# The query projection of a cross attention as seven block products, and the attention run in two halves of the tokens

## The edit

The queries of a task, four heads of 128 columns over 512 tokens, are a product of a 2 x 2 arrangement of blocks with another. They were four products of 128 x 512 outputs (each four steps of 128 in depth). They become seven block products in Strassen's way (each four matmuls of 256 columns), whose sums are put together in QT by VectorE; the last three are rotated out of QT, no longer out of PSUM. Sums of the weight blocks and of the input blocks are made on GpSimd. To have room for the input sums, the stage runs in two halves: the first two groups of tokens through all eight sets of weights, then the other two, with 1,024 tokens of the context in the buffer at a time; weights are loaded 16 times instead of 8, the output weights apart. The place of B, behind T, is as it was.

```diff
-PARTS = {CROSS0: [[("q", 0)], [("k", 0)], [("q", 1), ("q", 2), ("q", 3), ("v", 0)]],
+PARTS = {CROSS0: [[("q", 0), ("q", 1), ("q", 2)], [("k", 0)],
+                  [("q", 3), ("q", 4), ("q", 5), ("q", 6), ("v", 0)]],
...
-STAGES = [(0, HD16, 1), (1, CROSS0, 8), (2, "ffn0", FSETS), (3, HD16, 1), (4, CROSS1, 8), (5, "ffn1", FSETS)]
+STAGES = [(0, HD16, 1), (1, CROSS0, 16), (2, "ffn0", FSETS), (3, HD16, 1), (4, CROSS1, 8), (5, "ffn1", FSETS)]
...
+            elif what == "q":
+                readers = (("act",), ("dve",), ("act", "dve"), ("dve",), ("dve",), ("dve",), ("dve",))[i]
...
+            elif kind == CROSS0:
+                tasks[stage] = [Task(stage=stage, kind=kind, group=2 * half + t, sub=s, wset=wset + 8 * half + s,
+                                     last_set=s == 7, first=(half == 0 and s == 0 and t == 0))
+                                for half in range(2) for s in range(8) for t in range(2)]
...
+        def q_part(c, h):
+
+            return QT[:, 4 * h:4 * h + 4, 2 * c:2 * c + 2, :]
+
+        Q_DONE = {2: (0, 0), 4: (1, 1), 5: (1, 0), 6: (0, 1)}
...
         def _(pool):
+                        if what == "q" and i != 2:
+                            pool.wait_ge(s_qswap, n + i - 3)
+                        else:
+                            pool.wait_ge(by_act["pp"], u.act)
...
+                        pool.tensor_tensor(sw, sw, sinv, ALU.mult).then_inc(s_swsin, 1)
                         pool.wait_ge(s_swsin, r + 1)
+                        if what == "q" and i != 2:
+                            pool.wait_ge(s_qcos, n + i - 3)
...
+                        pool.tensor_tensor(dst, dst, sw, ALU.add).then_inc(s_rope, 1)
...
         def _(act):
+                        if task.kind == CROSS0 and what == "q" and i in (4, 5, 6):
+                            act.wait_ge(by_dve["pp"], u.dve)
+                            act.wait_ge(s_rope, r - 1)
+                            src = q_part(*Q_DONE[i])
+                            sw = SW[:, r % 2, :].rearrange("p (b j s) -> p b j s", b=4, j=2)
+                            act.activation(sw[0:64], src[64:P], ACT.Copy)
+                            act.activation(sw[64:P], src[0:64], ACT.Copy).then_inc(s_qswap, 1)
+                            continue
...
         def _(dve):
+                    def times_cos(i):
+                        part = q_part(*Q_DONE[i])
+                        dve.wait_ge(s_qswap, 3 * (task.n - cross0_first) + i - 3)
+                        dve.tensor_tensor(part, part, half_table(cosT, task.group, Q_DONE[i][1]), ALU.mult).then_inc(s_qcos, 1)
...
+                        if task.kind == CROSS0 and what == "q" and i != 2:
+                            c21, c12, c22 = q_part(1, 0), q_part(0, 1), q_part(1, 1)
+                            dst, other = {1: (c12, c21), 3: (c22, c12), 4: (c22, c22), 5: (c21, c12), 6: (c12, c12)}[i]
+                            dve.wait_ge(full["pp"], u.n + 1)
...
+                            dve.tensor_tensor(dst, other, block_of(ps[:, :]), ALU.add).then_inc(by_dve["pp"], 1)
+                            if i >= 5:
+                                times_cos(i - 1)
+                            if i == 6:
+                                times_cos(6)
+                            continue
...
         def _(pe):
+                        pairs = ((a11, b11), (s[1], t[:, 1]), (a12, b21), (s[2], t[:, 2]), (s[0], t[:, 0]),
+                                 (a22, t[:, 3]), (s[3], b22))
...
+                            a, b = pairs[i]
+                            fresh = i not in (2, 5, 6)
+                            for j in range(2):
+                                for c in range(2):
+                                    ins = pe.matmul(ps[:, j * 256:(j + 1) * 256], a[:, c, j * P:(j + 1) * P], b[:, c, :],
+                                                    start=fresh and j == 0 and c == 0, stop=True, skip_group_check=True)
```

More of the change, by code:

```diff
@@ L196, in project @@
             rope = None
-            if task.kind == CROSS0 and what != "v":
+            if task.kind == CROSS0 and (what == "k" or what == "q" and i in (2, 4, 5, 6)):
                 rope = self.ropes
@@ L371, in build @@
                 self.finish_norm()
+            if n == 2:
+                self.turn_norms(0)
             self.turn_norms(1)
@@ L716, in w1_blocks, with q_sums, q_blocks, cross_sums @@
             return [w1[:, 2 * r:2 * r + 2, c * P:(c + 1) * P] for c in range(2) for r in range(2)]
+        def q_sums(n):
+            if n == 0:
+                return [SUM[:, k] for k in range(4)]
+            flat = (VR[:, 0, 512:1024], VR[:, 1, 512:1024], PT[:, 1, 0:512], PT[:, 1, 512:1024])
+            return [b.rearrange("p (c n) -> p c n", c=2) for b in flat]
+        def q_blocks(wq):
+            return [wq[:, 2 * r:2 * r + 2, c * 256:(c + 1) * 256] for c in range(2) for r in range(2)]
+        def cross_sums(group):
+            at = 2 * GT + group % 2 * GT
+            return HT[:, :, at:at + GT].rearrange("p k (c n) -> p k c n", c=2)
+        def q_part(c, h):
+            return QT[:, 4 * h:4 * h + 4, 2 * c:2 * c + 2, :]
+        Q_DONE = {2: (0, 0), 4: (1, 1), 5: (1, 0), 6: (0, 1)}
         def held_of(group):
-            buf = VB[:, group, :] if group < 2 else VR[:, group - 2, 512:1024]
+            buf = VB[:, group % 2, :]
             return buf.rearrange("p (i n) -> p i n", i=2)
@@ L786, in decoder_kernel @@
         s_osw = sem("output_weight_sums_ready")
+        s_wo = [sem("output_weights_even_loaded"), sem("output_weights_odd_loaded")]
+        s_qsum = sem("query_weight_sums_ready")
+        s_xbs = sem("cross_input_block_sums_ready")
+        s_qswap = sem("query_block_halves_swapped")
+        s_qcos = sem("query_block_times_cos")
         s_held = sem("held_sum_added")
@@ L813, in set_kind @@
                 if w < sets:
-                    return stage, kind, w % 4 if kind == CROSS1 else w
+                    return stage, kind, w % 4 if kind == CROSS1 else w % 8 if kind == CROSS0 else w
                 w -= sets
@@ L822, in decoder_kernel @@
             _, kind, sub = set_kind(w)
-            parts = 2 + (sub < 3) + (sub % 2 == 0) if kind == CROSS1 else 2 if kind == "ffn0" else 4 if w else 6
+            parts = (2 + (sub < 3) + (sub % 2 == 0) if kind == CROSS1 else 2 if kind == "ffn0"
+                     else 3 if kind == CROSS0 else 4 if w else 6)
             dma_count[w % 2] += 16 * parts
             loaded[w] = dma_count[w % 2]
+        cross0_sets = [w for w in range(n_sets) if set_kind(w)[1] == CROSS0]
+        first_set = cross0_sets[0]
+        hd_tasks = [t for t in cross_tasks if t.stage == 0]
         stage3 = [t for t in cross_tasks if t.stage == 3]
@@ L834, in blocked, with half_table, block_of @@
             return ap.rearrange("p (g k) -> p g k", g=n)
+        def half_table(table, group, h):
+            at = group * GT + h * 256
+            return blocked(table[:, at:at + 256], 4).unsqueeze(2).to_broadcast([P, 4, 2, SEQ])
+        def block_of(ps):
+            return ps.rearrange("p (j b s) -> p b j s", j=2, b=4)
         def read(eng, ring, *uses):
@@ L878, in _, with load_set @@
                 sp.dma_start(dst, consts[name]).then_inc(s_const, 16)
-            def load_set(w):
+            def load_set(w, output=False):
                 stage, kind, sub = set_kind(w)
@@ L895, in load_set @@
                     width, head = 512, P
+                    s_o = s_wo[w % 2]
+                    if output:
+                        sp.dma_start(o, do[sub * width:(sub + 1) * width, :].rearrange("(j p) n -> p j n", p=P)).then_inc(s_o, 16)
+                        return
                 else:
@@ L907, in load_set @@
                 sp.dma_start(v, dv[:, sub * head:(sub + 1) * head].rearrange("(c p) n -> p c n", p=P)).then_inc(s, 16)
-                sp.dma_start(o, do[sub * width:(sub + 1) * width, :].rearrange("(j p) n -> p j n", p=P)).then_inc(s, 16)
+                if kind != CROSS0:
+                    sp.dma_start(o, do[sub * width:(sub + 1) * width, :].rearrange("(j p) n -> p j n", p=P)).then_inc(s, 16)
             def load_codes(m):
@@ L968, in _ @@
                     load_set(1)
+                    load_set(1, output=True)
+                if st.kind == "MASK":
+                    sp.wait_ge(full["pp"], hd_tasks[-1].quarters[-1].kv.n + 1)
+                    load_set(2)
+                if st.kind == "A" and st.task.kind == CROSS0 and st.part == 2 and st.task.group % 2:
+                    sp.wait_ge(full["pp"], st.items[-1][2].n + 1)
+                    if st.task.wset + 2 in cross0_sets:
+                        load_set(st.task.wset + 2)
+                    if st.task.last_set and not st.task.last_group:
+                        for c in range(KC):
+                            sp.dma_start(HT[:, c, 0:2 * GT], ctx_T[c * P:(c + 1) * P, 2 * GT:TOK]).then_inc(s_ctx, 16)
                 if st.kind == "FC":
@@ L996, in _ @@
```

(130 more changed lines are left out.)

17 lines of the change are left out of this document (6 added, 11 removed).

## The program it belongs to

```python
# x: 32 x 64 x 512, ctx: 32 x 64 x 512; H = 32 heads of D = 128, 8 key heads
q = (x @ Wq).reshape(nb, q_len, H, D).transpose(0, 2, 1, 3)     # Wq: 512 x 4096
k = (ctx @ Wk).reshape(nb, q_len, KVH, D).transpose(0, 2, 1, 3)
v = (ctx @ Wv).reshape(nb, q_len, KVH, D).transpose(0, 2, 1, 3)
q = q * cos + rotate_half(q) * sin
k = k * cos + rotate_half(k) * sin
k, v = repeat(k, 4, axis=1), repeat(v, 4, axis=1)
scores = where(mask == 0, -1e9, einsum('bhqd,bhkd->bhqk', q, k) / sqrt(D))
x1 = einsum('bhqk,bhkd->bhqd', softmax(scores), v)
x = layernorm(x + x1.transpose(0, 2, 1, 3).reshape(nb, q_len, H * D) @ Wo)
```

## Where the time went without the edit

| | |
|---|---|
| median of 3 runs | 3583.14 us (3580.61 to 3583.88) |
| the profiled execution's own time | 3582.57 us |
| its span in the profile | 3580.8 us |
| TensorE (PE) busy | 3460.8 us, 97% |
| VectorE (DVE) busy | 2088.7 us, 58% |
| ScalarE (ACT) busy | 1136.6 us, 32% |
| GpSimd (POOL) busy | 1147.8 us, 32% |
| 500 to 1000 us, inside the change's stage: PE, DVE, POOL, ACT busy | 500.00, 218.65, 203.91, 136.21 us |

### One profiled run, no edit

The page is one execution under the profiler, slowest core; times in us unless marked ns, Lnnn a source line. Parts: engine busy times, 40 slices in busy tenths (PEclk is TensorE's granted clock), DMA queues, the critical chain, the costliest instruction groups (busy, mean ns, idle before and its releaser), DMA issues.

```text
span 3580.8 us, 43559 instructions
## 1 busy us (share of the span) xinstructions
PE 3460.8 (97%) x15948; PEld 2313.5 (65%) x15976; DVE 2088.7 (58%) x3587; ACT 1136.6 (32%) x2075; POOL 1147.8 (32%) x1188
## 2 busy tenths in 40 slices
PE   7999999999999999988999889999999999999997
PEld 5665667766776677666888766665665565555554
DVE  6784444444444444455777878744454336888875
ACT  3443322222222222222111134424343334444430
POOL 4555343434344443433233345510011101121211
PEclk9999999999999999999999999999999999999999
DMA  5001000000000000000000200011010000111101
GB/s 187 30 1 42 1 30 1 30 1 30 1 30 30 1 30 1 13 16 1 24 13 24 54 26 13 1 50 37 18 37 21 26 18 24 36 47 36 48 18 47
DMA packets 88943, 97.93 MB, mean 27 GB/s; under 512 B 24448, under 2 KB 63744, under 8 KB 88096
## 3 DMA queue, kind: packets, MB, share of 16 engines
q1 hardware_dynamic: 88736, 95.14, 8.7%
HBM read 90.94 MB, written 4.19 MB: 27 GB/s over the span
## 4 chain that ended last, share of the span: by engine, by line
PE 89%; DVE 7%; issue 2%; ACT 1%; POOL 1%; DMA 0%; SPq 0%; DVEq 0%; POOLq 0%; another core or an unknown queue 0%; ACTq 0%
PE pp L1812 37%; PE ou L1969 11%; PE ou L1812 6%; PE sc L1812 5%; PE ou L2093 5%; PE pp L2013 5%; PE ou L2062 5%; PE sc L1895 3%; PE tr L1913 3%; PE ou L1930 2%; PE ou L1948 2%; PE sc L1902 1%; PE sc L1884 1%; DVE small L1703 1%; DVE X L1713 1%
## 5 line engine op out<-in xcount | busy, mean ns | idle before, releaser
L1812 PE MATMUL pp<-HT,W 128*128 128x512 f32 (+1 forms) x3392 | 1096.7, 477 | 21.4 <-DMA W<-hd_v 10.1
L1812 PEld LDWEIGHTS pp<-HT,W 128*128 128x128 f32 x3392 | 544.1, 193 | 474.4 <-issue 459.8
L1081 POOL TENSOR_TENSOR E<-E,small 128x512 f32<-128x512 f32 x256 | 264.6, 1055 | 1073.1 <-DVE small L1487 1073.1
L1053 POOL TENSOR_TENSOR SW<-SW,AUX 128x512 f32<-128x512 f32 x160 | 203.9, 1274 | 381.7 <-ACT SW L1218 381.6
L1217 ACT ACTIVATE SW<-pp 64x512 f32<-64x512 f32 x160 | 95.2, 595 | 656.8 <-PE pp L1812 656.7
L1812 PE MATMUL ou<-W,OT 128*128 128x512 f32 x640 | 285.4, 593 | 0.6 <-ACT OT L1369 0.6
L1223 ACT ACTIVATE E<-E 128x512 f32<-128x512 f32 x256 | 160.2, 629 | 376.6 <-DVE E L1596 375.4
L1536 DVE TENSOR_TENSOR QT<-pp,AUX 128x512 f32<-128x512 f32 x128 | 88.1, 689 | 304.8 <-ACT SW L1218 304.8
L1812 PEld LDWEIGHTS pp<-W,HT 128*128 128x128 f32 x1792 | 234.2, 191 | 16.3 <-issue 15.8
L1812 PE MATMUL pp<-W,HT 128*128 128x128 f32 (+1 forms) x1792 | 237.8, 290 | 0.0
L1594 DVE TENSOR_REDUCE small<-sc 128x8 f32<-128x512 f32 (+1 forms) x256 | 175.9, 687 | 89.4 <-PE sc L1884 43.7
(11 more groups left out here) (203 smaller groups left out, 5537.9 us busy)
## 6 DMA issues: line engine op xcount, KB each, us to landing
W<-cross_q SPq DMA_DIRECT2D x8, 1024.0 KB, 5.5
W<-cross_o SPq DMA_DIRECT2D x8, 1024.0 KB, 8.5
W<-cross_q SPq DMA_DIRECT2D x8, 768.0 KB, 4.8
W<-cross_o SPq DMA_DIRECT2D x8, 768.0 KB, 7.3
X<-x_tok SPq DMA_DIRECT2D x4, 1024.0 KB, 14.9
HT<-ctx_T SPq DMA_DIRECT2D x4, 1024.0 KB, 15.7
HT<-ctx_T SPq DMA_DIRECT2D x16, 256.0 KB, 5.0
out<-X SPq DMA_DIRECT2D x4, 1024.0 KB, 4.3
```

Source lines behind the costliest of these rows:

```text
L1053: pool.tensor_tensor(sw3, sw3, sinv, ALU.mult).then_inc(s_swsin, 1)
L1081: pool.tensor_tensor(e3, e3, rinv[:, n % 4, 0:blocks].unsqueeze(2).to_broadcast([P, blocks, 512 // blocks]), ALU.mult).then_inc(s_prob, 1)
L1812: ins = pe.matmul(ps, lhsT, rhs, start=i == 0, stop=i == len(pairs) - 1)
```

## Timing with the edit

The edit cost 7.5% of the run time.

The changed kernel takes 3850.35 us (3848.73 to 3852.93, 3 runs) against 3583.14: a ratio of 1.0749 (95% interval 1.0728 to 1.0771), 267 us slower. The span of its profile is 3846.9 us.

What follows compares the result with a forecast made beforehand. The prediction took TensorE's own work as the bound; -1.6 + 2.4 + 2.2 to 3.5 us made a round 3.0 to 4.3 us longer, times 30 rounds 90 to 130 us: 3688 us, 8 in 10 between 3655 and 3725.

Steps and rivals of the forecast that it cites:

- The bound: In the cross attention stage TensorE never pauses, so its own work is the bound.
- The saving: In the query projections TensorE sheds 1.6 us a task, about 50 us over 32 tasks.
- The first pause: In a projection's last part, the third block product waits about 2.4 us for VectorE, held by the attention output's sums.
- The second pause: Scores behind the transposes wait for GpSimd, which finishes the last query blocks late: 2.2 to 3.5 us.
- the meeting of VectorE and GpSimd: Cosine products run from SBUF on VectorE beside GpSimd, which may add up to 1.3 us to the wait for scores.
- the sum for a round: Over one round, the saving and two waits make it 3.0 to 4.3 us longer; times 30 rounds, 90 to 130 us.
- Loads and weight sums falling into slack: In the stage, loads and the sums of weight blocks fall into slack; no time was added for them.
- The way to the other side: The bank's wait and GpSimd's queue are absorbed, TensorE's saving stands: 3535 us; chance of faster 0.07.

## Afterwards

### Why the prediction was wrong

The main cause of the measured 267 us is two pauses of TensorE in each round, and its clock, which falls behind them. In the stage of the cross attention, 31 rounds from its first scores to its last, pauses take 162 us more than before. The same work done more slowly takes 146, as TensorE's busy time grew by 97 us although it had 49 us less to do; the mean granted clock fell from 1.00 to 0.91. So 162 + 146 - 49 is the stage's 259 us.

- **The bound.** That TensorE hardly paused before was read rightly: 7.6 us of idle time in the stage's 1,223.
- **The saving.** 1.6 us of TensorE's work a task was right. With the scores moved behind the output product, the sums of the attention output put later on VectorE and one exponential later on ScalarE, but all products of the change kept, steady rounds lasted 38.1 to 38.5 us against 39.8 before.
- **The first pause.** That the third product in the last part of a projection would wait for VectorE, busy with the sums of the attention output, was right: 2.07 us, where 2.4 were forecast.
- **The second pause.** That the scores, left directly behind the transposes, would wait for GpSimd was right: 3.15 us in many rounds and 2.8 on average, where 2.2 to 3.5 were forecast. (The 2.2 is a slip of 0.1: 6.5 - 4.4 is 2.1.) So was the meeting of VectorE and GpSimd: cosine products of 1.44 and 0.83 us and a GpSimd operation of 1.72 where it takes 1.27 alone. The Trainium skill, GPSIMD Engine Reference, section Specifications, has GpSimd's SBUF interfaces shared with VectorE, in contention with its instructions that read two inputs from SBUF. The trace agrees: 1.75 us for a sum of the attention output beside GpSimd, 0.69 without.
- **The step that failed is the sum for a round, "-1.6 + 2.4 + 2.2 to 3.5 = 3.0 to 4.3 us longer".** It priced a pause at its own length and put what follows it at nothing. The saving and the added pauses as measured come to -1.6 + 5.2 = 3.6 us, inside that range; the term that is missing is the work done at the lower clock behind a pause, 4.7 us a round (146 us over 31). With it a round is 8.3 us longer, and 31 of them make the 259 us, but for rounding.
- **Whether the clock fell because of the pauses.** The kernel before, with a pause of 3.36 us put into each round and nothing else changed, took 3831 us: its rounds grew by 8.0 us, the mean clock over the ten microseconds behind the pause was 0.54, and the scores took 7.09 us instead of 3.68. With the order of work mended as said above, the changed kernel ran its steady rounds at full clock and took 3577.4 us, 0.13% under the kernel before. That clears the products, their weight loads and the doubled loads of the loss in steady rounds. The Trainium skill, TensorE: Matmul & The Clock Gate, part 1, says that the throttled rate is the default and that activity lifts it. The traces agree: 1.00 in the stage before, where TensorE is busy almost without a break, and 0.54 behind the pause of 3.36 us.
- **The clock could be foreseen in kind.** In the same profile of before, from 1550 to 1650 us, where TensorE was idle for 16.8 us of 100, the granted clock was 0.90, against 1.00 in the stage. The prediction has no term for the clock.
- **Loads and weight sums falling into slack** was forecast for all rounds and shown for steady ones only. In the kernel with the order mended, three rounds where the halves meet lasted 44.2 to 46.9 us, and the first four 38.1 to 46.6, against 27.7 to 43.0 for the first four before. That is why it gains 5 us and not 49. TensorE's waits in the stage ended there on VectorE, ScalarE and GpSimd and none on a load; how much of them comes from the added sums was not tried.
- **The way to the other side**, waits absorbed and 3535 us, did not come about: both waits came, and even with them removed the time was 3577.4 us.

When a pause brings the clock down, and for how long, is not settled. In the kernel before with a pause of 1.45 us put into each round, rounds of 41.5 and of 44.8 us took turns in one execution; in the changed kernel with the scores moved behind the output product, a pause of 2.07 us left the clock up in one round and not in the next. What decides was not tried.

### What to carry to other kernels

Where TensorE runs without a break, a new wait of a few microseconds in each round can cost more than its length: in the kernel before, 3.4 us of waiting put into each round cost 8.0. So a saving of multiplications has to be checked against every queue that the new products feed, in order: when the last reader of a PSUM bank gets to it, and when the last link of the chain behind it ends. And a wait that is moved to another engine's queue is not removed: with the sums made later and the output product ahead of the scores, the pause only changed its place, to 6.1 us a round ahead of the output product, and the time was 3867 us.

### What the runs showed of the hardware that was not expected

- With a pause of 1.45 us put into each round of the kernel before, the granted clock fell to the lower level in 16 of 27 steady rounds (rounds of 44.8 us) and stayed up in the other 11 (41.5 us), four and three in turn.
- Behind a pause of 3.36 us put into each round of the kernel before, the clock was low for most of ten microseconds, at a mean of 0.54, in which the 32 small matmuls of the scores took 7.09 us instead of 3.68.
- One pause of 4.0 us a round, in the changed kernel with the sums of the attention output made later, cost about as much (3839.5 us) as the two of 2.1 and 3.2 us without that edit (3850.35 us).
